# Between an expert stage and an attention stage: one combine moved from GpSimd to VectorE, and the key split moved one quarter step ahead

**Profiler page.** The page is one execution under the profiler, slowest core; times in us unless marked ns, Lnnn a source line. Parts: engine busy times, 40 slices in busy tenths (PEclk is TensorE's granted clock), DMA queues, the critical chain, the costliest instruction groups (busy, mean ns, idle before and its releaser), DMA issues.

```text
span 1629.1 us, 20308 instructions
## 1 busy us (share of the span) xinstructions
PE 1247.5 (77%) x6546; PEld 809.8 (50%) x6546; DVE 970.6 (60%) x3198; ACT 655.1 (40%) x1473; POOL 455.4 (28%) x520
## 2 busy tenths in 40 slices
PE   4788797887879763888927888888888886388890
PEld 2556565665657542666713333333343333266670
DVE  3656758667685553666636656656566563366665
ACT  1232322423223211666613544445345444267660
POOL 1133021120211122355543123132241112245552
PEclk9868788989889765999958988989899898599996
DMA  9843920000000004466510000000000000455646
GB/s 330 299 136 136 370 79 6 9 14 1 14 5 10 14 13 142 157 220 203 167 58 14 13 13 14 17 23 14 0 14 11 4 14 13 143 188 196 201 161 174
DMA packets 79370, 147.11 MB, mean 90 GB/s; under 512 B 15617, under 2 KB 41121, under 8 KB 73249
## 3 DMA queue, kind: packets, MB, share of 16 engines
q1 hardware_dynamic: 69280, 125.29, 23.3%
q0 software_dynamic: 9984, 20.53, 3.6%
HBM read 80.44 MB, written 65.34 MB: 89 GB/s over the span
## 4 chain that ended last, share of the span: by engine, by line
PE 59%; DVE 23%; issue 6%; ACT 5%; POOL 3%; DMA 3%; SPq 1%; POOLq 0%; DVEq 0%; ACTq 0%
PE ps L724 53%; PE ps L727 7%; DVE nm L1877 3%; POOL yrow L685 2%; ACT light_arena L1204 1%; DVE light_stats L1414 1%; DVE light_arena L1437 1%; DVE light_arena L1475 1%; DVE light_arena L1439 1%; POOL xrow L654 1%; ACT light_arena L1167 1%; DVE ks L1885 1%; DVE oT L1821 1%; DVE onum L1819 1%; DVE off L1818 1%
## 5 line engine op out<-in xcount | busy, mean ns | idle before, releaser
L1877 DVE TENSOR_REDUCE nm<-ps 128x1 f32<-128x512 f32 x256 | 172.2, 687 | 174.2 <-PE ps L724 173.5
L685 POOL DMA_INDIRECT yrow<-yt,goal x184 | 184.5, 1003 | 206.7 <-DVE yt L1761 163.4
L1346 ACT ACTIVATE PT<-ps 128x512 f32<-128x512 f32 x256 | 148.0, 595 | 219.4 <-PE ps L724 219.1
L1754 DVE TENSOR_TENSOR hl<-hf,hh 128x512 fp32r<-128x512 f32 x184 | 127.7, 694 | 106.4 <-ACT hh L1263 103.3
L1256 ACT ACTIVATE hf<-ps,bcol 128x512 f32<-128x512 f32 x184 | 126.7, 689 | 105.2 <-PE ps L724 69.9
L724 PE MATMUL ps<-xTh,wt 128*128 128x512 f32 x368 | 130.0, 435 | 40.2 <-issue 37.1
L724 PE MATMUL ps<-ks,cqs 102*128 102x512 f32 x256 | 126.3, 500 | 9.2 <-DVE ks L1885 8.3
L724 PE MATMUL ps<-cqs,ks 102*128 102x512 f32 x256 | 119.3, 473 | 7.0 <-ACT cqs L1357 4.1
L724 PE MATMUL ps<-hh,wt 128*128 128x512 f32 x368 | 115.9, 396 | 0.0
L724 PEld LDWEIGHTS ps<-pA,light_arena 128*128 128x128 f32 x512 | 80.2, 227 | 40.5 <-issue 30.3
L724 PEld LDWEIGHTS ps<-ks,cqs 102*128 102x128 f32 x256 | 51.4, 201 | 95.8 <-issue 67.0
(11 more groups left out here) (324 smaller groups left out, 2486.9 us busy)
## 6 DMA issues: line engine op xcount, KB each, us to landing
wt<-wsplit SPq DMA_DIRECT2D x46, 1024.0 KB
xrow<-empty SPq DMA_DIRECT2D x2, 16770.0 KB, 50.3
xt<-xrow SPq DMA_DIRECT2D x46, 258.0 KB
wsplit<-split SPq DMA_DIRECT2D x16, 512.0 KB, 2.9
stage<-in_w_dram SPq DMA_DIRECT2D x16, 256.0 KB, 3.3
gy<-yrow SPq DMA_DIRECT2D x16, 256.0 KB, 3.3
gz<-yrow SPq DMA_DIRECT2D x16, 256.0 KB, 4.8
yrow<-yt,goal POOLq DMA_INDIRECT x184
```

The source lines that it names most:

```text
L685: nc.gpsimd.indirect_dma_start(out=yrow, out_offset=bass.IndirectOffsetOnAxis(ap=goal[:, n % TRING, t:t + 1], axis=0), in_=yt[:, n % 2, t, ...
L1346: nc.scalar.activation(PT[:, k % 2, t, :], ps[:, RING_BANKS[tile_n[1, n] % RING], :], ACT.Exp).then_inc(p_ready, 1)
L1754: nc.vector.tensor_tensor(hl[:, n % 2, c, :], hf[:, k % 2, :], hh[:, n % 2, c, :].bitcast(F32), ALU.subtract).then_inc(hl_ready, 1)
L1877: nc.vector.tensor_reduce(nm[:, a, h // HQ, t, h % HQ:h % HQ + 1], ps[:, RING_BANKS[tile_n[0, n] % RING], :], X, ALU.max, negate=True).the ...
```

**Timings so far.**

| | us |
|---|---|
| median of 3 runs | 1634.4 (1633.99 to 1634.53) |
| the profiled execution, its own time | 1630.78 |
| its span in the profile | 1629.1 |
| PE busy | 1247.5 (77%) |
| DVE busy | 970.6 (60%) |
| ACT busy | 655.1 (40%) |
| POOL busy | 455.4 (28%) |

**Computes.**

```python
# FFN of layer 1: 8 experts, the two best per token, gated
results = results + gate_per_expert[..., e:e + 1] * y        # over experts e
x = x + 0.5 * ffn(layernorm(x))
# attention of layer 1: 8 heads, DK = 128, DC = 32 (low rank), DR = 32
c_q, c_kv = h_t @ W_DQ + b_DQ, h_t @ W_DKV + b_DKV
q, k = concat([c_q @ W_UQ + b_UQ, c_q @ W_QR + b_QR]), concat([c_kv @ W_UK + b_UK, h_t @ W_KR + b_KR])
attn = softmax(q @ k.T / sqrt(DK + DR))
x = x + (attn @ (c_kv @ W_UV + b_UV)) @ W_O + b_O
x = x + 0.5 * ffn(layernorm(x))
```

**Modification.** Three things. For item 0 alone the gated results are added to `x` by VectorE with the helper that the end of the kernel already uses; items 1 to 7 stay with GpSimd. The constants of attention are written after PE's and ACT's last tile of the expert stage rather than after the last scatter, for which tiles change places in SBUF so that `kT` and `cqs` no longer lie over tiles that the scatter reads. ACT's rounding of a key moves from t = 1 to t = 0 and VectorE's split from t = 2 to t = 1.

```diff
         with ExitStack() as scope:
             wt, bcol = sb("wt", [P, TRING, WCOLS], F32R), sb("bcol", [P, TRING, FC + 1])
-            xt, yt = sb("xt", [P, TRING, T, RW]), sb("yt", [P, 2, T, D])
-            goal = sb("goal", [P, TRING, T], U32)
+            xt = sb("xt", [P, TRING, T, RW])
...
-            hf, hh, hl = sb("hf", [P, 2, S]), sb("hh", [P, 2, FC, S], F32R), sb("hl", [P, 2, FC, S], F32R)
+            hf = sb("hf", [P, 2, S])
+            yt, goal = sb("yt", [P, 2, T, D]), sb("goal", [P, TRING, T], U32)
             yT = sb("yT", [P, 2, S])
+            hh, hl = sb("hh", [P, 2, FC, S], F32R), sb("hl", [P, 2, FC, S], F32R)
...
             ks, cqs = sb("ks", [KS, 2, H1, S], F32R), sb("cqs", [KS, 2, 3, S], F32R)
+            kT = sb("kT", [P, 2, S])
             inv0, off, onum = sb("inv0", [P, S]), sb("off", [P, S]), sb("onum", [P, S])
+            gy = sb("gy", [P, 2, 2, T, D])
...
             def side(b):                                   # GpSimd
                 yield from idle(LEAD - 25)
-                pool.wait_ge(gathered[b % 2], 32 * (b // 2 + 1))
...
+                if b > 0:
+                    pool.wait_ge(gathered[b % 2], 32 * (b // 2 + 1))
...
-                if t == 1 and key_at(u) is not None:       # ACT
+                if t == 0 and key_at(u) is not None:
                     g = H1 * b + key_at(u)
                     act.wait_ge(kh_psum, g + 1)
...
             def attention_setup():                         # VectorE
-                for n in (NT - 1, NT - 2):
-                    dve.wait_ge(y_out[n % 2], results_out(n))
+                dve.wait_ge(yT_ready, NT)
                 nc.vector.memset(cqs[KMAX:KS].bitcast(F32), 1.0)
...
             def side(b):                                   # VectorE
                 a, n = b % 2, NB + b
                 yield from idle(LEAD - 20)
+                if b == 0:
+                    dve.wait_ge(gathered[0], 32)
+                    combine(0, gy[:, 0]).then_inc(combined, 3)
                 dve.wait_ge(combined, 3 * b + 3)
                 stats(mlane, "m_", b, x[:, b])
...
-                if t == 2 and key_at(u) is not None:       # VectorE
+                if t == 1 and key_at(u) is not None:
                     h = key_at(u)
                     dve.wait_ge(kR_ready, H1 * b + h + 1)
```

More of the change, by code:

```diff
@@ L385, in build @@
             wt, bcol = sb("wt", [P, TRING, WCOLS], F32R), sb("bcol", [P, TRING, FC + 1])
-            xt, yt = sb("xt", [P, TRING, T, RW]), sb("yt", [P, 2, T, D])
-            goal = sb("goal", [P, TRING, T], U32)
+            xt = sb("xt", [P, TRING, T, RW])
             xTh, xTl = sb("xTh", [P, 2, S], F32R), sb("xTl", [P, 2, S], F32R)
-            hf, hh, hl = sb("hf", [P, 2, S]), sb("hh", [P, 2, FC, S], F32R), sb("hl", [P, 2, FC, S], F32R)
+            hf = sb("hf", [P, 2, S])
+            yt, goal = sb("yt", [P, 2, T, D]), sb("goal", [P, TRING, T], U32)
             yT = sb("yT", [P, 2, S])
+            hh, hl = sb("hh", [P, 2, FC, S], F32R), sb("hl", [P, 2, FC, S], F32R)
         with ExitStack() as scope:
             ks, cqs = sb("ks", [KS, 2, H1, S], F32R), sb("cqs", [KS, 2, 3, S], F32R)
+            kT = sb("kT", [P, 2, S])
             inv0, off, onum = sb("inv0", [P, S]), sb("off", [P, S]), sb("onum", [P, S])
+            gy = sb("gy", [P, 2, 2, T, D])
             oT = sb("oT", [P, NQ, S])
             cqT, cqR = sb("cqT", [3 * DC, S]), sb("cqR", [3 * DC, S], F32R)
-            kT, kR = sb("kT", [P, 2, S]), sb("kR", [KS, S], F32R)
+            kR = sb("kR", [KS, S], F32R)
             ckt = sb("ckt", [P, 2, T, DC])
             nm = sb("nm", [P, 2, NQ, T, HQ])
-            gy = sb("gy", [P, 2, 2, T, D])
             PT = sb("PT", [P, 2, HQ, S])
@@ L694, in side @@
                 yield from idle(LEAD - 25)
-                pool.wait_ge(gathered[b % 2], 32 * (b // 2 + 1))
[L696 to L703, removed]
+                if b > 0:
+                    pool.wait_ge(gathered[b % 2], 32 * (b // 2 + 1))
+                    rows_of = gy[:, b % 2]
+                    for k in range(2):
+                        for t in range(T):
+                            i = nc.gpsimd.tensor_scalar(rows_of[:, k, t, :], rows_of[:, k, t, :], gk[:, b, k, t:t + 1], None,
+                                                        ALU.mult)
+                    i.then_inc(combined, 1)
+                    for k in range(2):
+                        pool.wait_ge(combined, 3 * b + 1 + k)
+                        nc.gpsimd.tensor_tensor(x[:, b], x[:, b], rows_of[:, k], ALU.add).then_inc(combined, 1)
                 yield from idle(25 - 14)
```

**Estimate beforehand.** The prediction took two stretches to matter: the chain from expert stage to attention, and the key's place inside attention. Gains of 5 + 2 + 3 = 10 us gave 1624.4 us, range 1616 to 1631.

**Effect.** New time over old: 1.0059, so slower.

The change made the kernel slower: 1640.86 us median (19 runs, 1634.12 to 1648.72) against 1632.59 us (19 runs, 1623.96 to 1639.78) for the kernel before. The ratio is 1.0059, with a 95% interval of 1.0040 to 1.0077.

The account below looks back on a forecast made before the run.

Parts of the forecast that it names:

- The combine on VectorE, 5 us on the path: Between expert stage and attention, item 0's scaling and adding moves from GpSimd (7.4 us) to VectorE (about 2.3): gain 5 us.
- The steps of the first item, 2 us: While item 0 runs alone in attention, one maximum fewer before the key saves 0.4 us in four or five steps.
- The transposed maxima's wait for the key, 5 us at most: Later items' maxima wait 17.4 us for the key; an earlier key takes off up to 5 us, counted as 3.
- the key moves ahead of one 0.65 us maximum: Inside attention, the key was said to pass one maximum of 0.65 us; the 2 and 3 us gains rest on it.
- The slower rival: Later attention steps: VectorE waits for unrounded keys, ACT's exponentials come later; 17 us lost against 7 gained, 1644 us; chance 0.04.

**Why the prediction was wrong.**

The main cause of the slowdown is the place that the two key instructions took in the queues of ACT and VectorE: ahead of the side work of their quarter step, which leads to PE's longest waits. With the same start and both instructions behind that side work the kernel took 1615.9 us, a ratio of 0.9887 to the kernel before, where the change as made has 1.0059; there VectorE's key stands one maximum ahead of its old place, ACT's rounding ahead of its old place for two heads of eight. The start is not the cause: without the moved keys it gave 0.9972, and the moved keys without it 1.0054. ACT's move alone is enough to make the kernel slower; how much VectorE's adds the runs do not separate.

- **The combine on VectorE, 5 us on the path: right.** From its first instruction to the statistics it took 2.35 us, where GpSimd took 7.40. With this part alone the kernel took 1627.2 us, a ratio of 0.9972 (0.9939 to 1.0004).
- **The steps of the first item, 2 us: right in kind, taken back by the clock in this profile.** The prediction let VectorE's own work, 3.24 us, limit a step that took 3.63. At equal clock a step fell by more than that: at 1.2 GHz from 5.05 us (key to key, 858.71 to 863.76 before) to 4.46 (851.73 to 856.19 after), at 2.4 GHz from 3.63 to 3.05 in the kernel that differs from the change by VectorE's key behind the side work, where full clock came at 852.5 us and the first item's key has the same place. But in the profile of the change PE was granted 1.2 GHz until 869 us, and before only until 863.5: its first three steps took 4.36 to 4.46 us, and from the first item's key projection to the second's it was 36.10 us instead of 34.36.
- **The transposed maxima's wait for the key, 5 us at most: right in sign, sized too small.** It fell by 14.0 us in all, from 17.4 to 3.4. What it gave was lost elsewhere.
- **The step that failed** is the sentence that the key moves ahead of one 0.65 us maximum. It looked at the heads' own instructions and left out what else is queued between the two places. On VectorE the key also passed the side work of the quarter t = 1, which the prediction's sum had at nothing; among it is the gate's maximum, for which PE's longest wait grew from 1.5 to 2.1 us; with the key behind that work it was 1.5 us again, at a ratio of 0.9982 (0.9943 to 1.0021). On ACT the rounding came right behind PE's product, for which ACT now waited 51 times, 20.1 us in all, and it passed the inverse of the denominators: it held it up by a 0.26 us wait for PE and its own 0.59 us, and through VectorE's division and query this came out on PE, whose wait grew from 2.89 to 3.75 us once in every item. With VectorE's key alone put behind the division that wait stayed at 3.7 us; with the rounding also behind the inverse it was 2.89 us again. VectorE's key, 0.73 us ahead of the same division, would by the timeline have delayed it almost as long; no run has it there with a later rounding. ACT's move alone, on top of the new start, took the kernel from a ratio of 0.9972 to 1.0043.
- **The slower rival** named ACT's exponentials behind the copy, 0.3 us in each of 56 steps, and 1644 us. That its time came near is luck; its mechanism gave a smaller part. PE's waits for exponentials grew by 5.3 us in all, from 2.9 to 8.2, not by 17, and VectorE waited for a key not yet rounded 5 times from 882 to 1360 us, 2.0 us in all.

The Trainium skill, "TensorE: Matmul & The Clock Gate", section "Architectural detail: the array is 16× 32×32, not 1× 128×128", says that ACT and DVE take their instructions in strict order; the trace agrees, since the inverse, which starts at once when it stands first, began only behind the 0.59 us copy.

The waits explain less than half of what a later item lost: it grew by 2.12 us, its idle time on PE by 0.86 us. The other 1.25 us is PE busy longer with the same products at a lower clock: 0.90 of full in all three windows, against 0.90, 0.92 and 0.92 before. These are windows of the changed kernel (length, PE busy, PEld, DVE, ACT and POOL busy, granted clock, DMA share, GB/s):

```profile
1108.00:1111.40 3.40, 3.05 (x16) 0.68 (x16) 1.53 (x11) 0.00 (x0) 0.00 (x0) 0.50 0.00 0
1111.40:1125.00 13.60, 10.85 (x58) 5.50 (x58) 10.87 (x40) 7.42 (x20) 4.16 (x5) 1.00 0.04 15
1125.00:1128.40 3.40, 3.40 (x17) 0.70 (x10) 0.00 (x0) 0.48 (x1) 2.63 (x3) 0.51 0.21 63
...
1142.10:1148.90 6.80, 6.14 (x26) 2.80 (x26) 3.17 (x6) 0.60 (x1) 4.41 (x7) 0.50 0.00 0
```

Three stretches at 1.2 GHz come in the length of an item: at 1142.1 us inside the long wait for the query, at 1108.0 us behind the wait for the gate's maximum, and at 1125.0 us behind two short idle times. The kernel with both key instructions behind the side work has two in an item, 6.8 and 3.4 us long, and runs from one to the next at full clock:

```profile
1063.30:1070.10 6.80, 6.37 (x26) 2.81 (x26) 3.60 (x7) 0.60 (x1) 3.98 (x6) 0.50 0.00 0
1070.10:1097.40 27.30, 22.52 (x124) 11.37 (x120) 16.10 (x40) 14.71 (x30) 6.16 (x10) 1.00 0.07 20
1097.40:1100.80 3.40, 2.99 (x16) 0.68 (x16) 2.25 (x12) 0.00 (x0) 0.00 (x0) 0.50 0.00 0
```

What PE did ahead of the stretch at 1125.0 us in the changed kernel stands in its timeline:

```profile
1122.42 0.50 PE L730 MATMUL ps<-cqs,ks 102*128 102x512 f32 x1 [0.69 <-ACT PT L1352]
...
1123.96 0.66 PE L733 MATMUL ps<-const,m_xn 128*128 128x128 f32 x4 [0.80 <-DVE gk L1682]
```

It idled 0.69 us for an exponential that stood behind side work and 0.80 us for the gate's weights; the clock fell 1 us later. That these two idle times of all did it is only argued. Nor is a third stretch the mark of the change, for two of the three items before have three as well; what differs is the time at 1.2 GHz. It is 13.6 to 13.8 us in each item of the change and 10.2 to 10.3 with both keys behind the side work, but 13.8, 10.2 and 10.2 in the kernel before and 10.2, 10.2 and 17.1 with the new start and the keys in their old places. So in the last two it varies from item to item with one order of the queues, and how much of the lower clock the new order brought on stays open. The Trainium skill, "TensorE: Matmul & The Clock Gate", section "A second HAM failure mode: psum-queue depth-cycling", tells of a kernel in which frequent short idle times of PE between groups of products let the clock swing. The stretch at 1125.0 us is in keeping with that, but no run here shows it.

**What to carry to other kernels.**

Before an instruction is moved up in an engine's queue, list everything that lies between the old and the new place, other stages' work too, and follow each of those to the engine that waits for it; a move by a quarter step can pass a chain that has nothing to do with the stage it was made for. The best of the places tried was behind the side work: on VectorE just ahead of the next maximum, on ACT for most heads the old place. And look at what the clock does behind a new wait on PE as well as at its length: here 0.86 us more of idle time in an item went with 2.12 us more of its length.

**What the runs showed of the hardware that was not expected.**

- Items of three kernels took the same time with different idle times on PE: 68.25 us with 11.73, 68.28 with 11.74 and 68.25 with 12.23 us idle. The busy time made up for it, 56.5 against 56.0 us. In each of the nine items PE was granted 1.2 GHz for 13.6 to 13.8 us. Why they settle at one length was not tried.
- At the start of attention the full clock came at very different points: at 852.0 to 880.9 us over the profiles, although PE had begun on the key projection between 837.8 and 848.7 us in all of them. Between 849 and 869 us the changed kernel kept PE busy for 16.78 of 20 us and was granted 1.2 GHz throughout.
- GpSimd took 7.40 us for scaling and adding what VectorE added in 2.31 us, with a fused instruction.
